# A four-layer graph network: attention loads by whole groups into doubled buffers, loops written out, clearing, norms and block loads moved

## The edit

The attention's loads become one for each group instead of one for each part, into buffers that alternate by the group's parity (edge rows, rows of `spread_v`, gathered rows, destination rows, reset flags); a load for group g + 2 is issued when group g has been used. The attention's `Fori` loops are written out on all engines, so gathers take their indices straight from `srcT` without a copy into `idx`; the relation pass' gathers are written out too and read `relT` directly, and VectorE's staging of indices goes. In the build a quad of steps waits for the bank of its last step instead of a bound from its first. Clearing `spread_v` moves from 5 stores on ScalarE's queue to 85 stores on SyncE's queue, between the stores of blocks. The norm that follows pass 2 is done lot by lot during that pass. Block loads of pass 4 start before the norms that precede it, and its first products wait lot by lot.

```diff
-        v_rows = rows[:, GRP:2 * GRP, :]
-        e_rows = carve(P, GRP * D).rearrange("p (b d) -> p b d", d=D)
-        dst_row = carve(P, GE).bitcast(I32)
+        v_rows = carve(P, 2 * GRP * D).rearrange("p (b d) -> p b d", d=D)
+        e_rows = carve(P, 2 * GRP * D).rearrange("p (b d) -> p b d", d=D)
+        dst_row = own_all[:, 0:2 * GE].bitcast(I32)
...
             def gather_pass(k):
-                        eng.wait_ge(sem("idx_staged"), g * GRP + (staged + b + 1))
-                        nc.gpsimd.nop(nofuse=True)
-                        eng.wait_ge(sem("rows_turned"), (g + (base - 2)) * GRP + (b + 1))
-                        nc.gpsimd.nop(nofuse=True)
-                        fetch(par, b)
...
+                for g in range(GR):
                     for b in range(GRP):
+                        if g >= 2:
+                            eng.wait_ge(sem("rows_turned"), (g - 2) * GRP + (b + 1))
+                        at = g % 2 * GRP + b
+                        gather(rows[:, at, 0:d], tab, index[:, g * GRP + b:g * GRP + b + 1]).then_inc(sem(f"rows_landed{at}"), 16)
...
             def attention_pass():
-                    if not first:
-                        eng.wait_ge(sem("att_u_turned"), (g - 1) * 2 + (part + 1))
-                    nc.gpsimd.tensor_copy(idx[:, a:b], srcT[:, bass.ds(g * GRP + a, b - a)]).then_inc(sem("att_idx_staged"), 1)
-                    eng.wait_ge(sem("att_idx_staged"), g * 2 + (part + 1))
-                    nc.gpsimd.nop(nofuse=True)
-                    for i in range(a, b):
-                        gather(rows[:, i, :], u_table, idx[:, i:i + 1]).then_inc(sem(f"att_rows_landed{i}"), 16)
...
+                for g in range(GR):
+                    for part, (a, b) in enumerate(PARTS):
+                        if g >= 2:
+                            eng.wait_ge(sem("att_u_turned"), (g - 2) * 2 + (part + 1))
+                        for i in range(a, b):
+                            at = g % 2 * GRP + i
+                            gather(rows[:, at, :], u_table, srcT[:, g * GRP + i:g * GRP + i + 1]
+                                   ).then_inc(sem(f"rows_landed{at}"), 16)
...
             def attention_loads():
-                step(0, True, False)
-                with nc.sync.Fori(1, GR - 2, 1) as g:
-                    step(g, False, False)
-                step(GR - 2, False, True)
...
+                for g in range(GR):
+                    more = g + 2 < GR
+                    if more:
+                        eng.wait_ge(sem("e_turned"), g * 2 + 2)
+                        edge_rows(g + 2)
+                    if g:
+                        sums_out(g - 1, 0)
+                    if more:
+                        eng.wait_ge(sem("att_edges_mixed"), g * 2 + 2)
+                        spread_rows(g + 2)
+                        dst_rows(g + 2)
+                        eng.wait_ge(sem("att_max_scanned"), g * 2 + 2)
+                        resets(g + 2)
+                    if g:
+                        sums_out(g - 1, 1)
...
+            wide = spread_v.rearrange("n d -> (n d)")[0:E * D].rearrange("(p n z) -> p n z", p=128, z=GE)
+            eng.wait_ge(sem("zeros_ready"), 1)
             for j in range(NST):
+                for n in range(j * GR // NST, (j + 1) * GR // NST):
+                    eng.dma_start(wide[:, n, :], zeros[:, :]).then_inc(sem("spread_zeroed"), 16)
                 eng.wait_ge(sem("blocks_copied"), (j + 1) * STORE)
...
             attention_loads()
-            eng.wait_ge(sem("x_new"), 2 * NL)
-            for c in range(NL):
+            load_blocks(4, 0)
+            eng.wait_ge(sem("mlp_input"), NL)
+            for c in range(1, NL):
                 load_blocks(4, c)
...
-                            need_tab[0:1, bass.ds(h * BODY + q * QUAD, 1)], engines=(mybir.EngineType.PE,),
+                            need_tab[0:1, bass.ds(h * BODY + (q * QUAD + QUAD - 1), 1)], engines=(mybir.EngineType.PE,),
...
+                        if k == 4 and n == 0 and i % LOT == 0:
+                            pe.wait_ge(sem("x_new"), NL + i // LOT + 1)
...
-                with nc.tensor.Fori(1, GR - 2, 1) as g:
+                for g in range(1, GR - 2):
                     step(g, False, False)
...
-                wide = spread_v.rearrange("n d -> (n d)")[0:E * D].rearrange("(p n z) -> p n z", p=128, z=GE)
-                for n in range(5):
-                    act.dma_start(wide[:, n * 17:(n + 1) * 17, :], zeros[:, None, :].to_broadcast([128, 17, GE])
-                                  ).then_inc(sem("spread_zeroed"), 16)
...
-            done(V.tensor_scalar(need, bcol, float(QUAD), None, ALU.add))
+            done(V.tensor_scalar(need, bcol, 1.0, None, ALU.add))
...
             for c in SEQ[2]:
                 product_of(LOTS[c], D, residual)
-            for c in range(NL + 4):
-                if c < NL:
-                    norm_open(LOTS[c], tile_of(x))
-                if 1 <= c <= NL:
-                    norm_close(LOTS[c - 1], x[:, :, :], x[:, :, :])
-                    signal("x_new")
...
+                norm_open(LOTS[c], tile_of(x))
+                norm_close(LOTS[c], x[:, :, :], x[:, :, :])
+                signal("x_new")
```

More of the change, by code:

```diff
@@ L167, in build @@
         start_dst = sb("start_dst", [LB, GRP], I32)
-        start_v = carve(LB, GRP * D).rearrange("p (b d) -> p b d", d=D)
+        start_v = own_all[0:LB, 2 * GE:2 * GE + GRP * D].rearrange("p (b d) -> p b d", d=D)
         first_edge = sb("first_edge", [P, NT], I32)
-        keep = carve(128, (GE + 1) // 2 + 1).bitcast(BF16)
+        KEEP = 2 * ((GE + 1) // 2 + 1)
+        keep = carve(128, KEEP).bitcast(BF16)
         run_s, run_n = carve(D, GE), carve(D, GE)
@@ L204, in build @@
         assert HL == 2
-        hidden = (eT, uT)
+        hidden = tuple(own_all[:, 2200 + h * LOT * P:2200 + (h + 1) * LOT * P] for h in range(HL))
         rel_rows = arena[:, 0:NT * NREL * D].rearrange("p (i d) -> p i d", d=NREL * D)
@@ L387, in attention_pass @@
                 eng.wait_ge(sem("first_edge_ready"), 1)
[L388 removed]
+                eng.wait_ge(sem("spread_zeroed"), 16 * GR)
                 eng.wait_ge(sem("uv_ready"), 1)
@@ L528, in attention_loads, with edge_rows @@
             def attention_loads():
-                def edge_rows(g, part):
-                    a, b = PARTS[part]
+                dst_line = t["dst"].rearrange("(a n) -> a n", a=1)
+                def edge_rows(g):
+                    at = g % 2 * GRP
                     for p, q in ROWS:
-                        eng.dma_start(e_rows[p:q, a:b, :], tiles(t["edge_attr_128"])[p:q, bass.ds(g * GRP + a, b - a), :]
-                                      ).then_inc(sem(f"e_rows_landed{part}"), 16)
@@ L544, in spread_rows @@
[L544 to L553, removed]
+                        eng.dma_start(e_rows[p:q, at:at + GRP, :], tiles(t["edge_attr_128"])[p:q, g * GRP:(g + 1) * GRP, :]
+                                      ).then_inc(sem(f"e_rows_landed{g % 2}"), 16)
@@ new lines, in dst_rows, with spread_rows @@
+                def dst_rows(g):
+                    at = g % 2 * GE
+                    eng.dma_start(dst_row[:, at:at + GE], dst_line[:, g * GE:(g + 1) * GE].to_broadcast([128, GE])
+                                  ).then_inc(sem(f"dst_row_landed{g % 2}"), 16)
+                def spread_rows(g):
+                    at = g % 2 * GRP
+                    for p, q in ROWS:
+                        eng.dma_start(v_rows[p:q, at:at + GRP, :], tiles(spread_v[0:E, :])[p:q, g * GRP:(g + 1) * GRP, :]
+                                      ).then_inc(sem(f"v_rows_landed{g % 2}"), 16)
@@ L555, in attention_loads, with resets @@
+                def resets(g):
+                    at = g % 2 * KEEP
+                    eng.dma_start(keep[:, at:at + GE], reset_v[:, g * GE + 1:(g + 1) * GE + 1].to_broadcast([128, GE])
+                                  ).then_inc(sem(f"keep_landed{g % 2}"), 16)
+                for g in range(2):
+                    edge_rows(g)
+                    dst_rows(g)
+                    resets(g)
                 eng.wait_ge(sem("v_spread"), 16 * NT)
@@ L559, in attention_loads @@
                 eng.wait_ge(sem("start_v_stored"), 16)
-                for part in range(2):
-                    spread_rows(0, part)
-                dst_rows(1, 0)
+                for g in range(2):
+                    spread_rows(g)
                 def sums_out(g, part):
@@ L570, in sums_out @@
                                       ).then_inc(sem(f"att_sums_written{part}"), 16)
[L572 to L586, removed]
-                step(0, True, False)
-                with nc.sync.Fori(1, GR - 2, 1) as g:
-                    step(g, False, False)
-                step(GR - 2, False, True)
-                for g in (GR - 2, GR - 1):
-                    for part in range(2):
-                        sums_out(g, part)
+                for g in range(GR):
```

(90 more changed lines are left out.)

41 lines of the change are left out of this document (4 added, 37 removed).

## The program it belongs to

```python
edge_index = jnp.stack([src, dst])
x = _layernorm(x + _L0_gnn_ref(x, edge_index, edge_weight, W1, b1, W2, b2, W3, b3))      # three GCN convolutions
x = _layernorm(x + _L1_gnn_ref(x, edge_attr_128, src, dst, w1, ..., gamma, beta))        # attention over edges
x = _layernorm(x + _L2_gnn_ref(x, src, dst, edge_weight, W, b, a1, gamma, beta, a2))     # weighted sum, batch norm
x = _layernorm(x + _L3_gnn_ref(x, weight, edge_weight, src, dst, edge_type_3))           # one matrix for each relation
# the attention:
u = lrelu(h @ w1); v = lrelu(h @ w2); k = lrelu(h @ w4)
attn = softmax over the edges of one dst, channel by channel, of u[src] * (v[dst] + e_ij @ w3) / sqrt(32)
agg  = segment_sum(attn * (k[dst] + lrelu(e_ij @ w5)), dst)
out  = layernorm(h @ w6 + agg); out = layernorm(out + mlp(out))
# the relations:
h = relu(segment_sum((feature @ weight[rel_type])[src] * norm, dst))
```

## Where the time went without the edit

| what | before |
|---|---|
| median of 3 runs | 2883.79 us (2883.58 to 2886.28) |
| the profiled execution: time, span | 2883.75 us, 2881.9 us |
| busy: PE, DVE, ACT, POOL | 1819.6 us (63%), 1531.7 us (53%), 1111.4 us (39%), 1529.0 us (53%) |
| DMA moved | 476.00 MB, mean 165 GB/s |
| instruction queues of the DMA | 57 packets, 0.63 MB |
| 425 gathers of `u`, mean | 1343 ns |
| 425 gathers of the relation table, mean | 1208 ns |
| gathers of `sums` at the attention's end, already written out | 1.21 us each, 0.30 us idle between |
| last instruction of the attention's scans ends | about 1821 us |

### One profiled run, no edit

The page is one execution under the profiler, slowest core; times in us unless marked ns, Lnnn a source line. Parts: engine busy times, 40 slices in busy tenths (PEclk is TensorE's granted clock), DMA queues, the critical chain, the costliest instruction groups (busy, mean ns, idle before and its releaser), DMA issues. The chain is left out here.

```text
span 2881.9 us, 43790 instructions
## 1 busy us (share of the span) xinstructions
PE 1819.6 (63%) x8170; PEld 1180.0 (41%) x8171; DVE 1531.7 (53%) x3466; ACT 1111.4 (39%) x2880; POOL 1529.0 (53%) x1280
## 2 busy tenths in 40 slices
PE   1378989766684777777767777465974444444441
PEld 1356666522232555555555555242442222222220
DVE  4269878511013787777777787781042333333334
ACT  0045545400003666666666666210033333333331
POOL 3157754200006777777777777400006878778775
PEclk9589999967796999999999999577975555555555
DMA  3683242696564788777777777306614444444443
GB/s 81 218 289 130 104 90 107 252 384 254 231 274 99 187 201 202 199 202 196 196 201 201 200 201 197 90 0 261 273 42 118 108 105 108 105 108 105 108 104 75
DMA packets 447824, 476.00 MB, mean 165 GB/s; under 512 B 119541, under 2 KB 405115, under 8 KB 442647
## 3 DMA queue, kind: packets, MB, share of 16 engines
q1 hardware_dynamic: 354663, 379.46, 42.9%
q0 software_dynamic: 82144, 68.71, 10.5%
q10 hardware_dynamic: 10960, 27.20, 3.0%
HBM read 312.91 MB, written 161.10 MB: 164 GB/s over the span
## 5 line engine op out<-in xcount | busy, mean ns | idle before, releaser
L348 POOL DMA_INDIRECT big<-rel_table,idx x425 | 513.5, 1208 | 442.9 <-SPq L648 313.7
L348 POOL DMA_INDIRECT big<-u_table,idx x425 | 570.9, 1343 | 226.7 <-POOL idx L408 146.2
L749 PE MATMUL PS<-big,xT 125*128 125x250 f32 x1488 | 357.3, 389 | 103.6 <-ACT PS L1157 78.1
L808 PE MATMUL PS<-ident,big 125*128 125x125 f32 x425 | 182.9, 469 | 356.4 <-ACT big L1008 355.9
L749 PEld LDWEIGHTS PS<-big,xT 125*128 125x128 f32 x1488 | 271.4, 192 | 189.2 <-issue 163.4
L319 POOL TENSOR_TENSOR xT<-xT,tmp 125x1024 f32<-125x1024 f32 x93 | 176.0, 1894 | 234.9 <-DVE xT L1535 234.7
L808 PEld LDWEIGHTS PS<-ident,big 125*128 125x128 f32 x425 | 77.3, 182 | 463.7 <-ACT big L1008 438.6
L1437 DVE COPY idx<-relT 125x1 int32 (+1 forms) x435 | 65.5, 153 | 348.0 <-DMA big<-rel_table,idx 281.0
L1008 ACT ACTIVATE big<-big,weightT 125x128 f32<-125x128 f32 x425 | 159.6, 397 | 227.6 <-DMA big<-rel_table,idx 226.8
L772 PE MATMUL PS<-big,x 125*32 125x500 f32 (+3 forms) x700 | 189.1, 620 | 90.8 <-issue 53.4
L1153 ACT ACTIVATE big<-PS 128x250 f32<-128x250 f32 x316 | 119.8, 380 | 252.4 <-PE PS L749 184.7
(11 more groups left out here) (256 smaller groups left out, 3951.6 us busy)
## 6 DMA issues: line engine op xcount, KB each, us to landing
big<-adj SPq DMA_DIRECT2D x40, 3125.0 KB, 17.0
adj<-big SPq DMA_DIRECT2D x79, 500.0 KB, 2.6
sums<-big SPq DMA_DIRECT2D x85, 336.0 KB
spread_v<-zeros ACTq DMA_DIRECT2D x5, 5312.5 KB, 49.5
sums<-big SPq DMA_DIRECT2D x85, 280.0 KB
sums<-big SPq DMA_DIRECT2D x85, 224.0 KB
big<-in_edge_attr SPq DMA_DIRECT2D x85, 168.0 KB
big<-spread_v SPq DMA_DIRECT2D x85, 168.0 KB
```

What stands on the lines that cost most here:

```text
L348: return eng.indirect_dma_start(out=dst_ap, out_offset=None, in_=tab, in_offset=bass.IndirectOffsetOnAxis(ap=index, axis=0))
L749: nc.tensor.matmul(PS[:, bass.ds(cur[r], CB)], hots[:, at * 128:(at + 1) * 128], masks[:, at * CB:(at + 1) * CB], start=False, stop=True, ...
L808: nc.tensor.transpose(bank(part, d, P, (i - a) * P), rows[:, par * GRP + i, 0:d], ident[0:P, 0:P]).then_inc(sem("rows_turned"), 1)
```

## On the chip

Faster: a run takes 7.7% less time than it did.

The changed kernel took 2660.3 us (median of 4 runs, 2650.72 to 2676.06) against 2883.68 us before in the same comparison: a ratio of 0.9232, 95% interval 0.918 to 0.9283, some 223 us less. The profiled execution is the longest of the four, with a span of 2674.3 us, 207.6 us shorter than that of before.

The account below looks back on a forecast made before the run. The prediction held that no one engine bounds the kernel, each stage having its own limit, with the attention longest. Gains of 110 + 45 + 20 + 10 + 5 = 190 us gave 2694 us, range 2620 to 2790.

Parts of the forecast that it names:

- Attention, forecast 110 us: Attention pass: doubled buffers and whole-group loads cut waits for single buffers, from 10.4 to 9.1 us a group, 110 us gained.
- The floor: Attention: a group cannot fall under VectorE's 8.2 us, nor far under GpSimd's five gathers with their gaps, 8.2 us.
- The allowance of 0.9 us for hand-over gaps: Attention: a group was expected at 9.1 us with hand-over gaps, above the 8.2 us limit.
- Build, forecast 45 us: Build: the lower bank requirement removes part of TensorE's 103.6 us idle, 78.1 ended by ScalarE clearing banks; 45 us gained.
- Early block loads, forecast 20 us: Before the channel aggregation: two block loads moved into a 60 us gap without DMA gain 20 us.
- Norms, forecast 10 us: Last dense pass: norms moved into it gain 10 us.
- relation pass, forecast 5 us: Relation gather pass: 1.53 us per GpSimd instruction against 1.21 + 0.30 us for written-out gathers; 5 us gained.
- The rival, stalls for fetching the written-out loops,: Attention: fetching written-out loops stalls 3.5 us a group, 298 us, kernel about 2990 us; chance of slower 0.10.

## Review

### Why the prediction was right, and where its sum was not

The forecast was 2694 us in a range of 2620 to 2790 us; 2660.3 us was measured. Direction and range held, by a sum whose two largest terms were off in size and, more important, put down to causes that are only a part of the story or none of it. That the total came so near is in part luck: the attention gave 51 us more than forecast, and the build and the relation pass together some 20 us less.

**The main cause is the attention, 161.4 us of the 207.6 us between the two profiled executions: two engines that issue transfers, GpSimd and SyncE, each had a list of instructions as long as the group itself. The change shortened both, and behind the shorter lists a second buffer of gathered rows could pay.** Before, a group took 10.38 us, and of 884 us GpSimd waited only 14.6 us and SyncE 24.7 us for anyone else. With GpSimd's loop alone written out and its copies of indices dropped, the attention took 878.1 us instead of 882.3; with SyncE's loop alone written out, 858.2 us; with both, and all buffers single, 785.8 us. So the two lists together are worth 96.5 us, and neither shows its price while the other stands. The other 64.9 us, down to 720.9 us, came only with the rest of the change on top: the doubled buffers, the loads by whole groups and the written-out loops of TensorE, ScalarE and VectorE.

**Attention, forecast 110 us, measured 161.4 us.** The step read VectorE's wait for destination rows and TensorE's for edge and gathered rows as the price of single buffers, and took 9.1 us a group as what doubling would leave. It counted GpSimd as busy 7.6 of 10.4 us and left out the gaps after its own copies and gathers (219.5 us of 884 us), and SyncE's time stands in no term. But with SyncE's loop alone written out and every buffer single, the wait for edge rows fell from 97.6 to 14.1 us and that for destination rows from 103.7 to 11.9 us, of 700 us; with GpSimd's loop alone written out, that for gathered rows fell from 76.9 to 2.5 us. These waits were the two lists being late. Doubling matters for the gathered rows, once the lists are short: with one buffer of gathered rows in the changed kernel the attention took 813.4 us, 92.5 us more. With all buffers doubled and only the index copies put back, it took 845.6 us. The prices of the single parts overlap and are not to be added up.

The floor was read rightly: 8.2 us by VectorE and 8.2 us by five gathers, against 8.48 us measured, with VectorE 95% busy. The allowance of 0.9 us for hand-over gaps was three times too large; 0.3 us is left. How much the fewer, larger loads would bring by themselves was not tried, nor the written-out loops of TensorE, ScalarE and VectorE; with one buffer of gathered rows, all of them together brought nothing (813.4 us, against 785.8 us without them).

The Trainium skill, page "Trainium Kernel Development and Optimization", Key Constraints, says that transfers issued from several queues run on the same 16 DMA engines, and that issuing from several engines saves only the sequencer's issue time. No run here spread one list over several engines; what an issuing engine's time can be worth is shown: with both loops written out, one group's 18 transfers left SyncE in 8.55 us, where they took 10.31 us in a group of the loop. The Trainium skill, page "Trainium Kernel Development and Optimization", Best Practices, advises to double-buffer so that DMA overlaps with compute. Here that paid behind the shorter lists: doubled buffers, with the loads by groups and the other written-out loops, gained 64.9 us once neither list was long (785.8 to 720.9 us) and 12.6 us while GpSimd still copied indices (858.2 to 845.6 us).

**Build, forecast 45 us, measured 30.3 us, by another mechanism.** (On the mean of four traces each, of the two kernels and of variants that share this stage, it is 25 us.) The step took 78.1 us of TensorE's wait for cleared banks as many small waits that a lower requirement would remove. It held one wait of 52.2 us: ScalarE issued three clearing stores for 54.38 us and copied nothing for 60.87 us. With the old requirement put back the changed kernel's build took 429.8 us, between the 427.5 and 431.7 us of kernels with the new one, so no worth of the requirement can be seen. Without the 52.2 us the build of before is 405.6 us; after, it took 427.5 us. So about 22 us were lost again, which the forecast had called little. In the same kernels TensorE's loading of bank offsets and requirements into its registers took 18 to 25 us longer in all (163.3 to 165.0 us with the old build, 183.3 to 188.1 us with the clearing stores between the stores of blocks). That these stores cause it is argued, since they are what is left of the change there; they were not tried alone.

**Early block loads, forecast 20 us; the stretch from the attention to the relation products gained 8.5 us in the two profiled executions, but about 23 us on the mean of four traces each, of the two kernels and of variants that share this stretch** (328.3, 333.2, 333.4 and 340.0 us with the old order of loads; 299.8, 305.7, 317.1 and 319.8 us with the new). So the size of the forecast was about right. Pass 4 started 134.7 us after the last sum instead of 158.4. This was paid for: the first two loads of 3,125 KB were issued from 1628.05 us on, just before the gathers of the end rows, whose median time to landing rose from 4.0 to 10.0 us and whose longest from 4.5 to 19.0 us. VectorE's first work on them began 29.3 us after the last sum instead of 15.5, and TensorE stood idle for 43.82 us instead of 29.86 us; in all four traces with the early load it was 43.4 to 44.3 us, in the four without 29.6 to 29.9 us. Pass 4 itself, paced at its start by the norms lot by lot and then by 50 matmuls of about 0.43 us a lot, took 156.7 us instead of 141.4.

The rest of the spread goes with TensorE's clock. After the change its granted clock was 0.50 from 58 to 88 us after the last sum and 0.51 from 88 to 115 us, its lower level of 1.2 GHz; before, it was 0.82 from 60 to 89 us and 1.00, 2.4 GHz, from 89 to 105 us. The MLP's products took longer for it. In each four the stretch is the shorter the higher the clock was from 58 to 115 us, in the order of the times above: 0.85, 0.74, 0.74 and 0.63 with the old order of loads, 0.88, 0.76, 0.51 and 0.50 with the new. So the low clock of the profiled execution is not shown to be the early load's doing: the highest of the eight stands beside it too. These are readings of traces; no run took the load away alone.

**Norms, forecast 10 us, measured 9.8 us; relation pass, forecast 5 us, measured nothing.** The dense passes, in whose last the norms now lie, took 3.0 us longer, so that 6.8 us of the 9.8 are left. Each gather of the relation pass costs 1.21 us and 0.30 us before the next, written out or not: 646.1 us before and 646.5 us after from first gather to last scan. VectorE's copies of indices there had never stretched these 0.30 us. Removing a copy helped where GpSimd made it itself.

**The rival, stalls for fetching the written-out loops,** did not come. Packets on the instruction queues rose from 57 to 129 over the whole kernel (0.63 to 1.46 MB), 0.2% of the DMA engines' span, and the attention's group fell to 8.48 us while the DMA share there rose to 1.01. The Trainium skill, page "Runtime: NRT & Kernel Launch", Instruction fetch mechanics, says that an engine fetches the next code on its own queue while it executes, and that the cost is mostly hidden; this trace agrees.

### What to carry to other kernels

Before reading a wait for a transfer as a lack of buffers, open the list of the engine that issues it: an issuer that hardly waits for anyone can itself be the bound, and there can be two of them, in which case a remedy for one alone shows little. Count the gaps after its instructions as well as its busy time. Take address arithmetic and small staging copies out of such lists first, then double the buffer that the issuer waits for. Ask of every early load whose transfers it will be in front of, and of every large store which engine's work stands still while it is issued. Before pricing a stage by one pair of traces, look how far the same stage varies between traces.

### What the runs showed of the hardware that was not expected

A large store can hold the engine that issues it: of five stores of 5,312.5 KB, issued by ScalarE one after the other, the first two took 0.44 and 6.51 us of its instruction stream and the last three 54.38 us, 18.1 us each. At the 328 GB/s that the DMA moved from 99 to 180 us, one such store takes 16.6 us (an estimate), so from the third on an issue lasted about as long as a transfer. An issue of SyncE took 0.34 to 0.67 us in the rows of one group, whether the loop is written out or not, but from one kind of transfer to the next the loop with computed addresses spent 0.1 to 0.7 us, and the written-out one with constants 0.04 to 0.05 us. A gather whose indices GpSimd has just copied starts 0.87 us after the copy instead of the 0.30 us that follow another gather; two copies a group, with the wait for each, cost 124.7 / 85 = 1.5 us a group in the changed kernel. TensorE's 372 loads of bank offsets and requirements into its registers in the build took 163.3 to 165.0 us in all in four traces, and 183.3 to 188.1 us in the four in which SyncE issued 85 more stores at the same time.
